# An early-fusion mixture-of-experts layer: expert biases carried inside other products, and tokens sorted by expert in two halves of the batch

## The diff under test

`GROUPS` becomes 2. Each group is four turns with its own regions, table and counts, and the pairs run in the order shared 0 (10), expert 0 (46), shared 1 (10), expert 1 (46). The group 0 sums, 20 tiles, are done one per pair from pair 62 on; the other 20 come at the end. The regions' last rows are initialised at the seventh shared pair of each group.

The up and gate biases stand as two more rows (high and low part) under the second contraction half of the low product, whose left side has ones there; a copy of those weights, `wb2`, is made by ScalarE during the first pairs. The down bias becomes one product of a shared pair, of the token's 17 weights with the 17 bias rows; VectorE keeps the weights in `wkeep` and TensorE turns them. The low parts are split in two instructions. Besides, the copy of `rowbuf` before the scatter moves from GpSimd to ScalarE.

```diff
-GROUPS = 1
+GROUPS = 2
@@ turns: GpSimd, ScalarE, VectorE
-                if s == 8:
-                    buf = rowbuf[turn % 2]
-                    pool.wait_ge(S["x2n_act"], 3 * (turn + 1))
-                    pool.wait_ge(S["x2n_dve"], 2 * (turn + 1))
...
-                    pool.tensor_copy(buf[:, :, P + DB:WCOL], buf[:, :, P:P + DB]).then_inc(S["dup_ready"], 1)
+                    act.wait_ge(S["x2n_act"], 3 * (turn + 1))
+                    act.wait_ge(S["x2n_dve"], 2 * (turn + 1))
+                    buf = rowbuf[turn % 2]
+                    copy(buf[:, :, P + DB:WCOL], buf[:, :, P:P + DB], "dup_ready")
+                    own.mark(v.scalar_tensor_tensor(out=wkeep[:, turn * TILES:(turn + 1) * TILES, 0:E], in0=score[:, :, :], scalar=2.5,
+                                                    in1=keep[:, :, :], op0=ALU.mult, op1=ALU.mult))
@@ SyncE: initialisation
-                sp.wait_ge(S["table_ready"], 3 * (g + 1))
+                sp.wait_ge(S["table_ready"], 2 * (g + 1))
+                for k in range(2):
+                    sp.wait_ge(S[f"scattered{2 * g + k}"], 16 * TPG * TOPK // 2)
...
-                if q == INIT_ROWS:
-                    init_rows(GROUPS - 1)
+                kind, g, i = SEQUENCE[q]
+                if kind == "shared" and i == INIT_ROWS:
+                    init_rows(g)
@@ ScalarE: pairs
+                if SEQUENCE[q][0] == "shared":
+                    copy(wt[:, q % 2, :], AT_[q % 2][0:ES, 2 * P:4 * P], "wt_ready")
...
+            def low_weights(e):
+                copy(wb2[0:DB, e, :], wx[0:DB, e, WB:WB + 2 * HID], "wb_ready")
+
             split_high(0)
+            low_weights(E)
             for q in range(NPAIR + 1):
+                for e in range(2 * q, min(2 * q + 2, E)):
+                    low_weights(e)
@@ VectorE: pairs
-                v.tensor_tensor(hl_l[:, q % 2, :], XT[q % 2][:, :], hl_h[:, q % 2, :].bitcast(F32), ALU.subtract).then_inc(S["low_ready"], 1)
+                for part, done in ((np.s_[:, 0:2 * P], "low_ready"), (np.s_[0:DB, 2 * P:4 * P], "lowB_ready")):
+                    rows, cols = part
+                    v.tensor_tensor(hl_l[rows, q % 2, cols], XT[q % 2][rows, cols], hl_h[rows, q % 2, cols].bitcast(F32), ALU.subtract)\
+                     .then_inc(S[done], 1)
@@ TensorE: pairs
-                    mm(o, hot[j], bug[:, :], start=True, stop=False)
-                    mm(o, high[:, A], w[j](WA_H, WA_L), start=False, stop=False)
-                    mm(o, low[:, A], w[j](WA_H, WA_L), start=False, stop=False)
+                    mm(o, high[:, A], w[j](WA_H, WA_L), start=True, stop=False)
                     mm(o, high[:, A], w[j](WA_L, WB), start=False, stop=False)
                     mm(o, high[:, B], w[j](WB, WD_H), start=False, stop=False)
-                    ins = mm(o, low[:, B], w[j](WB, WD_H), start=False, stop=True)
+                    pe.wait_ge(S["low_ready"], q + 1)
+                    mm(o, low[:, A], w[j](WA_H, WA_L), start=False, stop=False)
+                    pe.wait_ge(S["lowB_ready"], q + 1)
+                    ins = mm(o, low[0:DB + 2, B], w2[j], start=False, stop=True)
...
+                if kind == "shared":
+                    for j in range(2):
+                        ins = tr(AT_[q % 2][0:ES, (2 + j) * P:(3 + j) * P], wkeep[:, g * TPG + 2 * i + j, :])
...
-                    mm(o, hot[j], bdn[:, :], start=True, stop=False)
-                    mm(o, a_h[:, q % 2, c], w[j](WD_H, WD_L), start=False, stop=False)
+                    if shared:
+                        mm(o, wt[:, q % 2, c], bdn[0:ES, :], start=True, stop=False)
+                    mm(o, a_h[:, q % 2, c], w[j](WD_H, WD_L), start=not shared, stop=False)
```

More of the change, by code:

```diff
@@ L82 @@
 STAGES = 2
-K_IOTA, K_VALID, K_TOK, K_PAD, K_SEL, K_BLK, K_COL, K_SHARED, K_MASK, K_END = np.cumsum([0, E, TILES, TILES, GT * TOPK, E, 2, BLOCKS, 1, BB]).tolist()
+K_IOTA, K_VALID, K_TOK, K_PAD, K_BLK, K_MASK, K_END = np.cumsum([0, E, TILES, TILES, GT * TOPK, 2, BB]).tolist()
 def order():
@@ L155, in early_fusion @@
         xd = nc.dram_tensor("xd", (NTOK, WCOL), F32, kind="Internal").ap()
+        bugd = nc.dram_tensor("bugd", (2, ES, 2 * HID), F32, kind="Internal").ap()
         ytok = nc.dram_tensor("ytok", (YROWS, D), F32, kind="Internal").ap()
@@ L176, in early_fusion @@
         bug = sb("bug", [P, 2 * HID], F32R)
-        bdn = sb("bdn", [P, D], F32R)
-        onehot = [sb(f"onehot{g}", [P, BLOCKS], F32R) for g in range(GROUPS)]
-        onehot_sh = sb("onehot_sh", [P, 1], F32R)
+        bdn = sb("bdn", [P, D])
+        wkeep = sb("wkeep", [P, TURNS * TILES, ES])
         table = [sb(f"table{g}", [P, 4], I32) for g in range(GROUPS)]
@@ L264, in early_fusion @@
         scan = [sb1(f"scan{i}", [P, 8 + E]) for i in range(2)]
[L265 to L269, removed]
+        am = slotv[:, :, :].rearrange("p t e -> p (t e)")
+        cmpb, cmpn = (am[:, 2 * E * i:2 * E * (i + 1)].rearrange("p (k e) -> p k e", k=2) for i in range(2))
+        t2 = [am[:, 4 * E + 2 * i:4 * E + 2 * i + 2] for i in range(8)]
         p1.close()
@@ L276, in early_fusion @@
         hl_h, hl_l = sb("hl_h", [P, 2, 4 * P], F32R), sb("hl_l", [P, 2, 4 * P], F32R)
+        wb2 = sb("wb2", [DB + 2, ES, 2 * HID], F32R)
+        wt = sb("wt", [ES, 2, 2 * P])
         glu, act_t = sb("glu", [P, 2, 2, HID]), sb("act_t", [P, 2, 2, HID])
@@ L288, in early_fusion @@
         wbig = [h2f[:, i * 7 * D:i * 7 * D + BIGW] for i in range(2)]
-        bias_raw = h2f[:, 17 * D:17 * D + 2 * HID + D]
+        bias_raw = h2f[:, 17 * D:17 * D + 2 * HID]
         par_early = x2A[:, 0:EARLY * 36].rearrange("p (t k) -> p t k", t=EARLY)
@@ L300, in early_fusion @@
             nmr_ready xn_act xn_dve xT_done xT_act xT_dve y_done y_act y_dve ascore_done nbias_ready prob_ready pimg_ready
-            pT_done pT_act pT_dve z_done z_act z_dve aout_done h2_ready nmr2_ready x2n_act x2n_dve dup_ready xd_out0 xd_out1 xd_out2 xd_out3 xd_out4
+            pT_done pT_act pT_dve z_done z_act z_dve aout_done h2_ready nmr2_ready x2n_act x2n_dve dup_ready bug_ready bug_out wb_in wb_ready wt_ready xd_out0 xd_out1 xd_out2 xd_out3 xd_out4
             xd_out5 xd_out6 xd_out7
@@ L304, in early_fusion @@
             scattered0 scattered1 scattered2 scattered3 cnt_done table_ready
-            xr_in0 xr_in1 xr_in2 xr_in3 xr_in4 xr_in5 xt_done high_ready low_ready ug_done sl_ready act_ready at_done ah_ready al_ready dn_done y0_ready y1_ready
+            xr_in0 xr_in1 xr_in2 xr_in3 xr_in4 xr_in5 xt_done high_ready low_ready lowB_ready ug_done sl_ready act_ready at_done ah_ready al_ready dn_done y0_ready y1_ready
             yidx_ready y_out0 y_out1 y_out2 y_out3 yt_clear yt_in0 yt_in1 yt_in2 yt_in3 sum_ready
@@ L596, in _ @@
             load(wbig[1][:, 0:KQ * D], wout_big, "loads_big")
-            load(bias_raw, bias2, "bias_in")
+            load(bias_raw, bias2[:, 0:2 * HID], "bias_in")
+            load(bdn[:, :], bias2[:, 2 * HID:], "bias_in")
             for g in range(GROUPS):
@@ L622, in route @@
             def route(s, turn):
-                if s == 7 and turn == GT - 1 and GROUPS > 1:
-                    init_rows(0)
+                return
             def weights(i):
+                if i == 0:
+                    sp.wait_ge(S["bug_ready"], 1)
+                    for k in range(2):
+                        sp.dma_start(bugd[k], bug[k * SLOT:k * SLOT + ES, :].bitcast(F32)).then_inc(S["bug_out"], 16)
                 if i + STAGES < len(staged):
@@ L645, in load_pair @@
                     sp.wait_ge(S["x2n_dve"], 2 * TURNS)
+                    sp.wait_ge(S["bug_out"], 32)
+                    load(wb2[DB:DB + 2, :, :].bitcast(F32), bugd, "wb_in")
                 if m >= 0:
@@ L657, in load_pair @@
                 if i == 0:
-                    sp.wait_ge(S["table_ready"], 3 * (g + 1))
-                    sp.wait_ge(S[f"scattered{2 * g}"], 16 * TPG * TOPK // 2)
-                    sp.wait_ge(S[f"scattered{2 * g + 1}"], 16 * TPG * TOPK // 2)
+                    sp.wait_ge(S["table_ready"], 2 * (g + 1))
                     sp.wait_ge(S[f"init_out{g}"], 16 * (1 + E))
@@ L713, in _ @@
                 pool.memset(buf, SENTINEL if buf.shape[-1] == 4 else 0.0).then_inc(S["pool_setup"], 1)
-            for buf in (ev[:, :, NQ:NQ + 1], v_sb[:, :, HD:VD]):
+            for buf in (ev[:, :, NQ:NQ + 1], v_sb[:, :, HD:VD], wkeep[:, :, E:ES]):
                 pool.memset(buf, 1.0).then_inc(S["pool_setup"], 1)
@@ L731, in attend @@
             def attend(s, turn):
-                if s == 8:
-                    buf = rowbuf[turn % 2]
-                    pool.wait_ge(S["x2n_act"], 3 * (turn + 1))
-                    pool.wait_ge(S["x2n_dve"], 2 * (turn + 1))
-                    if turn >= 2:
-                        pool.wait_ge(S[f"scattered{lane(turn - 2)}"], 16 * TILES * TOPK * nth(turn - 2))
-                    pool.tensor_copy(buf[:, :, P + DB:WCOL], buf[:, :, P:P + DB]).then_inc(S["dup_ready"], 1)
```

(70 more changed lines are left out.)

## The program it belongs to

```python
scores = softmax(xt @ gate_w + gate_b)
...
_, idx = jax.lax.top_k(s_masked, TOPK_E)
w_full = zeros((T, E)).at[arange(T)[:, None], idx].add(take_along_axis(orig_scores, idx, 1) * 2.5)
up = silu(einsum('td,edh->teh', xt, Wu) + bu)          # e: 16 experts, d: 192, h: 128
gt = einsum('td,edh->teh', xt, Wg) + bg
act = up * gt * w_full[:, :, None]
y = einsum('teh,ehd->td', act, Wd) + w_full @ bd
sh = silu(xt @ sWu + sbu) * (xt @ sWg + sbg)
y = y + sh @ sWd + sbd
```

## Where the time went without the edit

| what | value |
|---|---|
| median of 3 runs | 872.77 us (871.66 to 874.09) |
| the profiled execution, its own time | 877.09 us |
| its span | 875.3 us |
| TensorE busy | 692.1 us (79%), 4912 products |
| VectorE busy | 561.6 us (64%) |
| ScalarE busy | 325.1 us (37%) |
| GpSimd busy | 463.8 us (53%) |
| mean granted TensorE clock | 0.859 of full speed |
| DMA | 112.15 MB, mean 128 GB/s |

### Its profile

How to read it: one execution, slowest core, us unless ns; L and a number is a source line. 1 busy time by engine, 2 the same in 40 slices (tenths; PEclk the granted TensorE clock), 3 DMA queues, 4 the chain that set the end, 5 groups by cost and what they waited for, 6 DMA issues and landing times.

```text
span 875.3 us, 18111 instructions
## 1 busy us (share of the span) xinstructions
PE 692.1 (79%) x4912; PEld 616.1 (70%) x4912; DVE 561.6 (64%) x2118; ACT 325.1 (37%) x797; POOL 463.8 (53%) x703
## 2 busy tenths in 40 slices
PE   3668999698999999977549699999999999990000
PEld 3556878487877778756549699999999999990000
DVE  2744575567686867574456457777777777764655
ACT  1206351344444444332114235555555555550000
POOL 7784999271726363636577303666666666661000
PEclk8959997779898989887759889999999999995555
DMA  5300000342424341313355534555555555545785
GB/s 166 105 3 19 19 1 1 130 144 83 153 91 148 104 152 46 119 48 112 104 180 176 173 107 130 160 160 166 157 165 160 160 159 160 160 123 200 243 253 187
DMA packets 69970, 112.15 MB, mean 128 GB/s; under 512 B 12028, under 2 KB 53826, under 8 KB 69602
## 3 DMA queue, kind: packets, MB, share of 16 engines
q1 hardware_dynamic: 47538, 66.52, 25.5%
q0 software_dynamic: 16768, 40.72, 13.4%
q10 hardware_dynamic: 5568, 3.76, 1.4%
HBM read 61.84 MB, written 51.62 MB: 130 GB/s over the span
## 4 chain that ended last, share of the span: by engine, by line
PE 62%; DVE 11%; POOL 9%; DMA 8%; SPq 4%; issue 3%; ACT 3%; POOLq 0%; DVEq 0%; ACTq 0%
PE bank L1347 12%; DMA yt<-ytok 5%; PE bank L1571 4%; PE bank L1572 3%; PE bank L1573 3%; PE bank L1574 3%; PE bank L1575 3%; PE bank L1576 3%; PE bank L1594 2%; PE bank L1593 2%; PE bank L1595 2%; PE bank L1407 2%; PE bank L1592 2%; PE bank L1389 2%; PE bank L1485 2%
## 5 line engine op out<-in xcount | busy, mean ns | idle before, releaser
L781 POOL DMA_INDIRECT ytok<-ysb,yidx x168 | 161.1, 959 | 142.9 <-DVE yidx L1311 113.1
L761 POOL DMA_INDIRECT xs<-rowbuf,slot_i x160 | 156.0, 975 | 71.3 <-issue 47.1
L1283 DVE TENSOR_TENSOR hl_l<-bank,hl_h 128x512 fp32r<-128x512 f32 x104 | 71.8, 691 | 6.7
L1294 DVE TENSOR_TENSOR a_l<-bank,a_h 128x256 fp32r<-128x256 f32 x104 | 44.1, 424 | 43.9 <-ACT a_h L792 43.5
L1288 DVE TENSOR_TENSOR act_t<-bank,glu 128x256 f32<-128x256 f32 x104 | 44.1, 424 | 43.2 <-ACT glu L921 43.0
L1347 PE MATMUL bank<-ident,xr 128*128 128x128 f32 x416 | 63.9, 278 | 9.7 <-DMA xr<-xd 9.7
L921 ACT ACTIVATE glu<-bank 128x256 f32<-128x256 f32 x104 | 39.9, 384 | 77.2 <-PE bank L1576 71.7
L792 ACT CAST a_h<-bank 128x256 fp32r<-128x256 f32 x104 | 38.8, 373 | 75.2 <-PE bank L1347 75.2
L792 ACT CAST hl_h<-bank 128x512 fp32r<-128x512 f32 x104 | 61.7, 594 | 8.1 <-PE bank L1347 8.1
L1572 PE MATMUL bank<-wx,hl_h 128*128 (+1 forms) x208 | 61.8, 297 | 0.0
L1573 PE MATMUL bank<-wx,hl_l 128*128 (+1 forms) x208 | 58.5, 281 | 0.0
(11 more groups left out here) (391 smaller groups left out, 2057.8 us busy)
## 6 DMA issues: line engine op xcount, KB each, us to landing
xr<-xs SPq DMA_DIRECT2D x168, 144.0 KB
yt<-ytok SPq DMA_DIRECT2D x32, 384.0 KB
xd<-rowbuf SPq DMA_DIRECT2D x8, 640.0 KB, 3.5
xr<-xd SPq DMA_DIRECT2D x20, 256.0 KB
patch_sb<-in_patches_dram SPq DMA_DIRECT2D x8, 384.0 KB
out_dram<-ot ACTq DMA_DIRECT2D x32, 96.0 KB
ytok<-ysb,yidx POOLq DMA_INDIRECT x168
xs<-rowbuf,slot_i POOLq DMA_INDIRECT x160, 2.5
```

The source lines that it names most:

```text
L761: pool.indirect_dma_start(out=xs[turn // GT], in_=rowbuf[turn % 2][:, t, :], in_offset=None, out_offset=bass.IndirectOffsetOnAxis(ap=slot_ ...
L781: pool.indirect_dma_start(out=ytok, in_=ysb[:, n % SLOTS_Y, j, :], in_offset=None, out_offset=bass.IndirectOffsetOnAxis(ap=yidx[:, n % SLO ...
```

## Timing with the edit

The edit cost 2.0% of the run time.

The kernel became slower: 891.28 us, the median of 4 runs (885.47 to 894.64), against 873.13 us before; the ratio is 1.0202, with a 95% interval of 1.0144 to 1.0261, so slower by 1.4 to 2.6%. The forecast was 839 us.

A forecast was written before the change was run, and what follows sets the result against it. TensorE was taken to set the pace of the pair stage, transfers that of the tail. Expert pairs -6, row wait -10, tail -40, sums among pairs +24 and turns -2 sum to -34 us: 839 us, range 814 to 864.

The forecast's parts named there:

- four products fewer let an expert pair fall from 3.08 to 2.75 us: Expert pairs: bias products removed from TensorE allow 2.67 us, taken as 2.75; with 92 pairs for 84, -6 us.
- a shared pair loses two products and gains two transposes, so no change: Shared pairs: the two products lost and two transposes gained cancel, 0 us.
- the wait of 9.7 us for shared rows goes: Shared pairs: the initialisation needed the last table; the first half's is there four turns earlier, -10 us.
- 20 sums leave the tail (-40) and return among pairs (+24): Tail and expert pairs: about 2.1 us a sum leaves the tail; pairs with sums take 3.7 to 4.3 us, not 2.75.
- its two terms, 2.25 and 1.25: Pairs with sums: VectorE works 2.25 us on each pair, and a sum gives it 1.25 us more.
- the turns gain 2 us: Turns: GpSimd no longer holds a scatter behind the next turn's copy, perhaps 2 us gained.
- The way in which it was to end slower: VectorE and dependencies hold pairs at 3.05 us, eight added cost 21 us, sums their full 40: about 885 us; slower 0.09.

The follow-up runs named there:

- the halves alone: The kernel before with two groups and only what the groups need, biases staying products of their own: 889.58 us, ratio 1.0193.
- the biases alone: The changed kernel with one group instead of two, so 84 expert pairs and 40 sums in the tail: 883.70 us, ratio 1.0158 to the kernel before.
- the four other kernels with the same turns: The changed kernel with rounded down-bias type (879.17 us), early table load (866.53), rounded type and 128 rows (874.29), or all three (847.62).

## Looking back

### Why the prediction was wrong

The main cause: both gains of the change are there, but two things in how its bias part was put to TensorE cost about 44 us, and the forecast saw neither. One is a load of two table entries into registers, which TensorE does for each expert pair; with nothing altered but that it stands ahead of a wait instead of behind it, the kernel took 866.53 us instead of 891.28 us. The other is the shared pair's new down-bias product, in plain f32 and over 17 rows; in the rounded type, which drops the low parts of its weights and biases, and over 128 rows the kernel took 874.29 us. With both repairs the same change took 847.62 us (0.973 of before) instead of 891.28 us (1.020). The forecast was 839.

**That four products fewer let an expert pair fall from 3.08 to 2.75 us: wrong, and with the shared pairs the largest miss (24 us).** It took 3.00 us. The step that failed was to subtract what the products take on TensorE and to let VectorE and the dependencies catch the rest in a rounded figure. A pair is also a ring: up products, gating, transposes, the load of the next pair's table entries into registers, up products. From the end of the activation to the first weight load with a register's address it took 0.68 us before and 0.66 us after. Before, TensorE still had 0.16 us of work when the activation was ready, and a bias product with a fixed address came ahead of the first product that needs a register, so TensorE had no idle time there. The change removed the products, and the weight loads now stand idle 0.40 us behind the transposes, inside the ring. With only that load moved ahead of the wait for the activation, an expert pair took 2.63 us. The forecast of 2.75 us was thus about right for a kernel in which the load is hidden; the load itself was not among its terms.

**That a shared pair loses two products and gains two transposes, so no change: wrong by 23 us.** It took 4.19 us instead of 2.90. The forecast put the new down-bias product at the price of the old one. But the old one was of the rounded type and over 128 rows, like its neighbours, and the new one is of plain f32 tiles with 17 contraction rows. With the rounded type alone a shared pair took 3.72 us and the kernel 879.17 us; with 128 rows as well, 3.20 us and 874.29 us. So, in this order, 0.47 us a pair is the type and 0.52 us the rows; plain f32 over 128 rows was not run. Of the remaining 0.30 us, 0.2 us stand ahead of the first down product (0.32 us from start to start, with 17 rows as with 128, against 0.12 before). The trace puts them on the added transposes and copy: the product starts 0.1 us after VectorE has ended the low part of the activation, which follows ScalarE's high part, which comes 0.27 us later for the copy of the turned weights ahead of it. The Trainium skill, FP8 and Floating Point Precision, section TensorE Precision Notes, gives true FP32 four passes through the array; the trace agrees in kind, with two records and 0.52 us from start to start where the rounded type with the same 17 rows took 0.25 to 0.28 us, but no run counts the passes. The Trainium skill, TensorEngine Tiling, section Tiling Modes, Key Properties, says that a change of the tiling mode drains TensorE; the distances of 0.21 to 0.28 us at changes between 17 and 128 rows, which fell to 0.11 to 0.16 us with 128 rows, fit that, though no run shows the mode itself, and a product of 66 rows had none.

**That the wait of 9.7 us for shared rows goes, the table being there earlier: wrong.** TensorE's wait fell to 5.6 us; the longest gap between pairs fell from 11.6 to 7.5 us over the usual. It never hung on the table, which VectorE began at 452 us, while the initialisations began at 486.7. It hangs on 16 initialisations that take SyncE's queue 15 to 16 us, with the next load of rows behind them. The first half's now lie under the end of the turns (444.6 to 460.1 us); the second half's do not. Nor did the halves shorten it: with the halves alone the gap was 11.6 us over the usual, as before, and with the biases alone, where one table is made at the end, 7.1 us. The gap goes with the pace of the shared pairs, under which the queue's time runs: over all eight kernels it was 11.6 us at 2.90 and 2.93 us a pair, 10.5 and 10.9 at 3.20, 8.8 at 3.72, and 7.1 to 7.5 at 4.19.

**That 20 sums leave the tail (-40) and return among pairs (+24): right in kind, both too large, the second more than twice.** The tail fell by 34.8 us, which is 1.74 us a sum and not 2.1; at that price 40 sums make 70 of the 85 us before, so by this estimate some 15 us of the tail do not shrink with the number of sums. The sums added 9.9 us to the second half's experts. The forecast took each at the tail's pace of transfers or at VectorE's busy time (3.7 us a pair, where its two terms, 2.25 and 1.25, make 3.5). The pairs were slower than 2.75 us, so there was more idle time to hide sums in. That is argued and not tried, but it fits the kernel with both repairs, where a pair takes 2.63 us: there the second half's experts took 14.4 us more than the first half's.

**That the turns gain 2 us: not shown; the two parts of the change pull apart, with the reason open.** The pairs' first gating came at 463.3 us, 3.5 us later than before. But in the four other kernels with the same turns it came at 460.4 to 466.7 us, so 3.5 us is no more than these differ by. With the biases alone it came 7.7 us earlier than before, with the halves alone 14.6 us later, each in one profiled execution. From the third turn's slots (VectorE's first step for where the rows go) to the sixth's it took 133.7 us before, 133.5 with biases alone, 143.4 with halves alone, 146.2 after and 141.2 to 143.1 in the four others: the halves lengthen the turns in which the first table is made by 8 to 13 us. VectorE's chain for that table takes only 3.1 us of it (321.9 to 325.0 us after). For the same 758 products of that stretch TensorE was busy 119.3 us before, at a mean granted clock of 0.90, 122.6 us with the halves alone (0.88) and 127.4 us after (0.84). So part of the stretch is a lower clock and part is idle time, and what brought on either was not tried. Whether the earlier start comes from the copy that left GpSimd was not tried either.

**The way in which it was to end slower: partly met.** It was that a pair stays at 3.05 us, for VectorE and its dependencies, and that the sums cost their full 40 us: about 885 us. The pair did stay near there, at 3.00, but for TensorE's load of the table; the sums cost a quarter of that, and the shared pairs made up for them. That the total came within 7 us of this figure is chance.

The halves by themselves did not pay: with the halves alone the kernel took 889.58 us (1.019), because rounding up to 92 pairs cost 25 us at 3.12 us a pair, the turns 14.6 us, and the sums with a slightly slower pair about 9.5 us, against 36 us from the tail. With faster pairs they are a part of a kernel at 0.973; what biases with both repairs would take without the halves was not run.

### What to carry to other kernels

Before an engine's work is subtracted from a loop that it seems to bound, measure the ring of dependencies beside it, with the instructions that no busy time shows (loads into registers, addresses) in it, and ask which removed instruction was hiding them; a load that needs no result of the loop belongs ahead of the loop's wait. A small product put among others is not priced by its columns: look at its type and at its contraction rows against its neighbours'. Work that leaves a tail is a gain only after what the split adds, here eight pairs by rounding up and a longer stretch of turns, is paid.

### What the runs showed of the hardware that was not expected

- Loading two table entries into registers behind a wait, ahead of a product with a register's address, left TensorE's weight loads idle for 0.40 us; with the load ahead of the wait the next weight load came 0.01 us behind those of the transposes.
- A plain f32 product of 17 rows and 192 columns among products of the rounded type took 0.52 us from its start to the next one's; the same product in the rounded type took 0.25 to 0.28 us, and one of the rounded type over 128 rows 0.11 us.
- Fewer contraction rows made a product dearer: with 17 rows a change to or from 128 rows took 0.21 to 0.28 us from start to start, with 111 zero rows added 0.11 to 0.16 us.
- Sixteen transfers with addresses from registers, their register loads among them, took SyncE's queue 16.0 us to issue, about 1 us each. TensorE waited 5.6 us for the load of rows behind them, though the loads of six pairs stood ahead of them.
